# A two-layer adaLN block on one core: another order of ScalarE's relus, squares and exponentials in the recurrent stage

## What was changed

Inside `body` of ScalarE's program, three calls move. The relus and squares of chunk 0, j = 2, 3, go ahead of the weight exponentials; those of chunk 1, j = 0, 1, go ahead of the sigmoid; and the inverse goes ahead of those of chunk 1, j = 2, 3. Nothing else is changed, and no wait is.

```diff
                     squares(u, 0, range(2))
                     if not last:
                         decays(u + 1)
+                    squares(u, 0, range(2, 4))
+                    if not last:
                         weights(u + 1)
-                    squares(u, 0, range(2, 4))
+                    squares(u, 1, range(2))
                     gate(u, last)
-                    squares(u, 1, range(2))
-                    squares(u, 1, range(2, 4))
                     if not last:
                         inverse(u + 1)
+                    squares(u, 1, range(2, 4))
```

## The program it belongs to

```python
for l in range(4):
    h = layernorm(x, ln1_w[l], ln1_b[l])                 # time mixing
    hh = time_shift(h)
    k, v, r = products of (h * tm + hh * (1 - tm)) with Wk, Wv, Wr
    sr = sigmoid(r)
    # wkv: a scan over the sequence of aa, bb and a running maximum pp
    #   e1 = exp(pp - qq), e2 = exp(ww - qq); out = (e1*aa + e2*v) / (e1*bb + e2)
    x = x + (sr * wkv(time_decay[l], time_first[l], k, v)) @ Wo[l].T
    h = layernorm(x, ln2_w[l], ln2_b[l])                 # channel mixing
    hh = time_shift(h)
    kf = square(relu(xk @ Wck[l].T))                     # 512 features, 4 blocks of 128
    x = x + sigmoid(xr @ Wcr[l].T) * (kf @ Wcv[l].T)
```

## Baseline

| what | value |
|---|---|
| profiled execution, its own time | 1321.35 us |
| its span | 1319.3 us |
| TensorE (PE) matmuls, busy | 1141.1 us, 86% |
| VectorE (DVE) busy | 802.6 us, 61% |
| ScalarE (ACT) busy | 584.8 us, 44% |
| exponentials L1417 and L1419, each | 1.04 us |
| two relus L1435 / two squares L1438 | 1.09 / 1.15 us |
| table load, sigmoid, table load (L1447, L1447, L66) | 1.28, 1.88, 1.28 us |
| two logarithms L1425 / two exponentials L1428 | 1.14 / 1.14 us |
| VectorE's product with the gates, L1569, in the body read | 1010.65 to 1011.88 us |
| idle of PE before L1299 (`up`), ended by the relus, 900 to 1200 us | 38.2 us |

### One profiled run, no edit

How to read it: one execution, slowest core, us unless ns; L and a number is a source line. 1 busy time by engine, 2 the same in 40 slices (tenths; PEclk the granted TensorE clock), 3 DMA queues, 4 the chain that set the end, 5 groups by cost and what they waited for, 6 DMA issues and landing times. The chain is left out here.

```text
span 1319.3 us, 14625 instructions
## 1 busy us (share of the span) xinstructions
PE 1141.1 (86%) x4104; PEld 482.5 (37%) x4104; DVE 802.6 (61%) x1447; ACT 584.8 (44%) x908; POOL 9.8 (1%) x28
## 2 busy tenths in 40 slices
PE   6689999999988389999999999758888798888698
PEld 3233333333333244444444444213333343333332
DVE  5767777666613935555555555467767766777355
ACT  4115555455543122222222222467666757666443
POOL 1000000000000000000000000000000000000000
PEclk9659999888887589999999999979988998899889
DMA  3701211100000045555555552100000000000001
GB/s 101 202 2 38 49 27 38 37 1 1 1 1 13 12 94 122 121 117 117 113 113 113 114 124 58 34 0 19 8 18 0 8 18 0 0 0 0 24 0 32
DMA packets 45292, 62.45 MB, mean 47 GB/s; under 512 B 16458, under 2 KB 38968, under 8 KB 39992
## 3 DMA queue, kind: packets, MB, share of 16 engines
q1 hardware_dynamic: 44420, 61.16, 20.1%
q10 hardware_dynamic: 832, 0.79, 0.2%
HBM read 55.87 MB, written 5.77 MB: 47 GB/s over the span
## 5 line engine op out<-in xcount | busy, mean ns | idle before, releaser
L685 DVE TENSOR_REDUCE part_max<-psum 128x1 f32<-128x512 f32 (+3 forms) x384 | 201.5, 553 | 88.9 <-PE psum L570 62.6
L657 ACT ACTIVATE pt<-psum 128x1024 f32<-128x1024 f32 (+1 forms) x192 | 152.5, 808 | 192.5 <-PE psum L588 153.2
L1077 DVE TENSOR_TENSOR moe_gu<-moe_silu,psum 128x512 f32<-128x512 f32 x132 | 90.7, 687 | 161.9 <-PE psum L1035 161.9
L1062 ACT ACTIVATE moe_silu<-psum 128x512 f32<-128x512 f32 x132 | 78.8, 597 | 235.5 <-PE psum L1026 235.5
L567 PE MATMUL psum<-ka,qa 72*128 (+4 forms) x384 | 134.2, 375 | 24.9 <-DVE part_max L685 15.7
L1026 PE MATMUL psum<-h,moe_wt 128*128 128x512 f32 x264 | 136.8, 600 | 0.6 <-ACT moe_wt L1055 0.6
L1035 PE MATMUL psum<-h,moe_wt 128*128 128x512 f32 x264 | 135.8, 596 | 0.0
L1017 PE MATMUL psum<-moe_hid,moe_wt 128*128 128x512 f32 x264 | 135.0, 593 | 0.7 <-DVE moe_hid L1086 0.7
L1299 PE MATMUL psum<-mix_c,wt_c 128*128 128x512 f32 x128 | 77.5, 725 | 41.4 <-ACT relu L1435 41.4
L585 PE MATMUL psum<-qa,ka 75*128 (+4 forms) x384 | 109.5, 348 | 4.1 <-DMA qa<-neg_t 2.5
L1086 DVE TENSOR_TENSOR moe_hid<-moe_gu,moe_comb 128x512 f32<-128x512 f32 x128 | 88.6, 692 | 16.7 <-DVE moe_gu L1077 8.0
(11 more groups left out here) (249 smaller groups left out, 1475.7 us busy)
## 6 DMA issues: line engine op xcount, KB each, us to landing
moe_comb<-comb_rows SPq DMA_DIRECT2D x64, 512.0 KB, 6.2
qa<-rows_q SPq DMA_DIRECT2D x24, 192.0 KB
ka<-rows_k SPq DMA_DIRECT2D x24, 192.0 KB
moe_raw<-in_L_ffn_eg_w SPq DMA_DIRECT2D x32, 64.0 KB, 5.7
moe_raw<-in_L_ffn_eu_w SPq DMA_DIRECT2D x32, 64.0 KB, 5.4
moe_raw<-in_L_ffn_ed_w SPq DMA_DIRECT2D x32, 64.0 KB, 5.1
rows_q<-part SPq DMA_DIRECT2D x4, 384.0 KB, 4.9
rows_k<-part SPq DMA_DIRECT2D x4, 384.0 KB, 4.9
```

The lines of the kernel that those rows point to most:

```text
L657: act.activation(pt[:, u % 4, :, 0:n], score_bank[u % 2][:, :, 0:n], ACT.Exp, scale=SCALE)\
L685: dve.tensor_reduce(part_max[:, h, slot:slot + 1], max_bank[n % 2][:, 0:nk], AX_X, ALU.max)\
L1062: act.activation(sg[:, c % 2, :], g_bank[:, :], ACT.Silu).then_inc(silu_done, 1)
L1077: dve.tensor_tensor(gu[:, c % 2, :], sg[:, c % 2, :], u_bank[:, :], ALU.mult).then_inc(gu_done, 1)
```

## On the chip

The kernel now needs 1.4% less time.

The kernel with the change takes 1303.2 us (median of 1302.37 to 1307.40), beside 1321.8 us before (1321.4 us above is the median of three of these four executions): the ratio is 0.9857, 95% interval 0.9822 to 0.9893, so it is 14 to 24 us faster. The profiled execution of after is the longest of its runs, 1307.4 us with a span of 1305.4 us.

The account below looks back on a forecast made before the run. Where the change acts, ScalarE and TensorE take turns, TensorE's products waiting for ScalarE's relus. About 1.2 us average gain per body, 8 us over seven, plus 3 in the last, gave likeliest 1311 us, between 1303 and 1322.

Parts of the forecast that it names:

- the path: In the body: nine products wait for ScalarE's second-chunk relus; after the change the last two end at 1016.2, 2.4 us earlier.
- Somewhat over half of seven bodies: TensorE's clock falls behind its idle time from about 1010.7 to 1014.5 in somewhat over half of the seven bodies.
- 2.4 us of gain for a body whose clock holds: Last two products at full clock, 0.86 us each, end at 1016.2: 2.4 us earlier than before.
- 0.7 us for one whose clock falls: Last two products behind TensorE's gap take 3.4 us if the clock falls, leaving a gain of 0.7 us.
- a microsecond more for each second body: The neighbouring body, slower before the change, would gain a microsecond more.
- a good part back: Where the clock falls, the next body's slow centring and output take back a good part of the 0.7 us gain.
- the last body: The final body has no inverse and gains about 3 us.
- The strongest way to slower: Clock falls in every body, staying low through four products of next body's norms: 1334 us; chance of slower 0.08.

## Review

### Why the prediction had the path right and the gain too small

**What made the kernel faster.** The relus and squares of chunk 1, j = 0, 1, now run ahead of the sigmoid and its two table loads. The products that needed them had stood in TensorE's list behind these 4.4 us of ScalarE, in a queue of nine; now seven of the nine have run 0.3 us after the end of the sigmoid and its loads, and two are left. With this second move alone the kernel took 1293.6 us instead of about 1320, and the recurrent stage from the end of its first body to the end of its eighth lost 29.0 us of 309.1. The first move alone gave nothing (1323.7 us, ratio 1.0002), and the inverse moved alone gave nothing (1322.0 us, ratio 1.0001).

**What of it the change gave away.** With both moves of squares and the inverse left last the kernel took 1280.0 us (ratio 0.9672, interval 0.9629 to 0.9714), against 1303.2 us for the change (0.9857, interval 0.9822 to 0.9893). Putting the inverse ahead of the last relus and squares costs 3.1 us for each of the seven bodies that have an inverse (21.8 us between the two traces). It has two parts, which a kernel with the change and three unread products in TensorE's gap tells apart (1295.7 us), since the clock fell nowhere in it. That kernel is 8.9 us shorter in the trace than the change: this is the clock. It is 12.9 us longer than the kernel with the inverse last, 2.0 us in each of six bodies and 0.8 in the seventh: this is the two logarithms and two exponentials of the inverse, which take ScalarE 2.1 us while TensorE waits for squares, 3.43 us instead of 1.35 us.

**The path was read rightly.** The prediction had the last squares start their products near 1014.5 on the time scale of before, 16.4 us after the decays began at 998.12; the trace after has 16.1 us (995.70 to 1011.83). It had TensorE idle for 3.8 us in front of the last two products; it was 3.43 us. It had the sigmoid finished 1.3 us before VectorE's product with the gates; it was done 1.4 us before, and VectorE did not wait for it.

**The clock fell about as often as forecast, and that was luck.** "Somewhat over half of seven bodies" was five of seven, but the prediction took the share from no row: it had one wait of 2.6 us with a fallen clock behind it. The Trainium skill, "TensorE: Matmul & The Clock Gate", section "HAM oscillation — how this bites in real kernels", tells that waits between bursts of matmuls let the clock fall, so that each burst starts at half rate. The trace agrees in bodies 1 to 5 and not in bodies 0 and 6, where the same wait of 3.43 us was followed by products at full clock. What the fall costs was measured by filling the gap with three products that nothing reads: the stage got 8.9 us shorter.

**The step that failed: what the slow clock takes back in the next body.** The prediction took 2.4 us of gain for a body whose clock holds, 0.7 us for one whose clock falls, a microsecond more for each second body, and then let the slow centring and output of the next body take "a good part back", which left 1.2 us on average and 8 us over seven. Before that deduction its prices come out nearly right: with the clock falling in bodies 1 to 5, as it did, they add up to 11.3 us, and the tails got shorter by 11.8 us. This is a sum in which errors cancel, since body 0 gained 0.9 us instead of 2.4 and all others a little more than their price: 1.0 and 1.1 us in bodies 2 and 4, 1.8 to 2.2 us in bodies 1, 3 and 5, 2.6 us in body 6. The deduction is what was wrong. It has to be over 3 us to bring 11.3 us down to 8, and 1.2 us were measured, all behind body 5, where the next centring ran at half clock (1.91 us). In bodies 1 to 4 it ran at full clock again (1.02 us as recorded), and nothing was given back.

**The other mis-sized term: the last body.** It was put at 3 us without a row of that body. It measured 4.7 us (33.07 to 28.40). The term left out the clock. Before the change TensorE waited 3.23 us behind the sigmoid, and its next products were slow: 1.63 and 1.91 us where 1.02 us is full clock, and 5.60 us for six where 5.31 us is. By these rows the slow clock cost about 1.8 us, an estimate, which is the 1.7 us by which the term was short. Without an inverse in the gap TensorE now waits 0.24 us and stays at full clock.

**What is not in the sum.** The profiled stage is 15.2 us shorter, the measured medians 18.6 us, with an interval from 14 to 24 us. The difference of 3.4 us has no known cause and is not assigned to the change: ahead of the stage, where the code of all kernels is the same, the first decays start anywhere from 857.4 to 867.9 us in the profiled runs. With 11 us forecast for the stage and 15.2 us found, 4 of the 8 us by which the forecast of 1311 us was too high are the stage's. The measured 1303.2 us stands at the lower edge of the range, 1303 us, and the ratio of 0.9857 on the 1321.4 us of before gives 1302.5 us, just below it. The strongest way to slower that was named, a clock that falls in every body and stays low through four products of the next, occurred in part behind body 5 alone, at 1.2 us.

**What stays open.** Why the clock held in bodies 0 and 6 behind the same gap is not settled, nor why it stayed low longer behind body 5.

### What to carry to other kernels

When one engine's list has a long step that nothing near it needs (here a sigmoid with two table loads, 4.4 us), put ahead of it the short steps that another engine's queue waits for; the gain is the length of the queue that is thereby taken from behind it, and part of it is lost again if another step is put in front of the last piece. Try the parts of a reordering singly: here one part carried it, one helped only beside it, and one cost over half of the gain (1303.2 us with it, 1280.0 us without, from about 1320). Count an idle gap of TensorE that lies on the path at its length plus, where the clock falls, the half-clock products behind it (here five times in seven, 1.4 to 1.8 us each), and read the last, different iteration of a loop from its own rows.

### What the runs showed of the hardware

- The same wait of 3.43 us was followed by products at 1.2 GHz in five bodies and at 2.4 GHz in two. Waits of 2.56 us did either too: in the kernel before, the granted clock behind one was 0.56 in body 2 and 1.00 in body 3, and the two products behind it took 3.53 and 1.98 us:

```profile
1002.53 3.53 PE L1299 MATMUL psum<-mix_c,wt_c 128*128 128x512 f32 x4 [2.56 <-ACT relu L1435]
...
1048.22 1.98 PE L1299 MATMUL psum<-mix_c,wt_c 128*128 128x512 f32 x4 [2.56 <-ACT relu L1435]
```

- Behind waits of 1.35 us, with both moves of squares and the inverse last, the two products ran at full clock in all seven bodies; so they did behind waits of 0.85 us in the kernel with the filled gap.
- A table load took 1.28 us and the sigmoid began 0.01 us after its end (1003.62 + 1.28 = 1004.90, sigmoid at 1004.91); the two squares before the load end at 1003.60, 0.02 us ahead of it, and the other six bodies with an inverse show the same. The Trainium skill, "ScalarE: Activation LUTs", section "What ACT_TABLE_LOAD costs", gives about 1283 ns for the load and about 1380 ns more for a drain. The first figure agrees, and the second does not show in these traces.
